# The normalised x1 written by ScalarE instead of VectorE, in a bidirectional RG-LRU layer with a sign-weight FFN

## The diff under test

The x1 pass (r1 + nm1) * rs1 moves from a DVE tensor_scalar to an ACT activation, rs1 * r1 + nmr1, with nmr1 = nm1 * rs1 in a new column of stat_sb that POOL computes right behind rstd1. On ACT, x1(j) stands behind a gelu and ahead of a norm2 in the loop, and among sq1, sq2 and norm2 in the tail.

```diff
--- before.py
+++ after.py
@@ -41,7 +41,7 @@
     vecs_sb = nc.alloc_sbuf_tensor("vecs_sb", [128, 8 * len(VEC_NAMES)], F32)
     dvec_sb = nc.alloc_sbuf_tensor("dvec_sb", [128, 24], F32)
     mhalf_sb = nc.alloc_sbuf_tensor("mhalf_sb", [128, 1], F32)
-    stat_sb = nc.alloc_sbuf_tensor("stat_sb", [128, 11 * NJ], F32)
+    stat_sb = nc.alloc_sbuf_tensor("stat_sb", [128, 12 * NJ], F32)
     psA = nc.alloc_psum_tensor("psA", [128, 2048], F32)
     psB = nc.alloc_psum_tensor("psB", [128, 2048], F32)
 
@@ -113,7 +113,7 @@
 
     def st(name, j):
         c = ["sum1", "nm1", "ssq1", "ve1", "rs1", "sum2", "nm2", "ssq2", "ve2", "rs2",
-             "nmr2"].index(name) * NJ + j
+             "nmr2", "nmr1"].index(name) * NJ + j
         return stat_sb[:, c:c + 1]
 
     def b6(j):
@@ -177,6 +177,7 @@
     s_ve2 = sem("s_ve2")
     s_rs2 = sem("s_rs2")
     s_nmr = sem("s_nmr")
+    s_nmr1 = sem("s_nmr1")
     s_o = sem("s_o")
 
 
@@ -407,12 +408,6 @@
             e.wait_ge(s_r1, j + 1)
             e.tensor_scalar_mul(st("nm1", j), st("sum1", j), -1.0 / D).then_inc(s_n1, 1)
 
-        def x1(j):
-            e.wait_ge(s_rs1, j + 1)
-            e.wait_ge(s_n1, j + 1)
-            e.tensor_scalar(x1v(j), r1_ap[j % 4], st("nm1", j), st("rs1", j),
-                            ALU.add, ALU.mult).then_inc(s_x1, 1)
-
         def scaled(i):
 
             e.wait_ge(s_p7, i + 1)
@@ -448,23 +443,19 @@
         y(8)
         r1(0)
         y(9)
-        x1(0)
         y(10)
         r1(1)
         y(11)
-        x1(1)
         scaled(0)
         y(12)
         r2(0)
         r1(2)
         y(13)
-        x1(2)
         scaled(1)
         y(14)
         r2(1)
         r1(3)
         y(15)
-        x1(3)
         scaled(2)
 
         for i in range(8):
@@ -472,23 +463,18 @@
             r2(2 + i)
             r1(4 + i)
             y(17 + 2 * i)
-            x1(4 + i)
             scaled(3 + i)
 
         r2(10)
         r1(12)
         scaled(11)
-        x1(12)
         r1(13)
         r2(11)
-        x1(13)
         r1(14)
         scaled(12)
-        x1(14)
         r2(12)
         r1(15)
         scaled(13)
-        x1(15)
         r2(13)
         scaled(14)
         r2(14)
@@ -549,6 +535,11 @@
             e.activation(x1v(j), r1_ap[j % 4], AF.Square, bias=st("nm1", j),
                          accum_out=st("ssq1", j)).then_inc(s_q1, 1)
 
+        def x1(j):
+            e.wait_ge(s_nmr1, j + 1)
+            e.activation(x1v(j), r1_ap[j % 4], AF.Identity, bias=st("nmr1", j),
+                         scale=st("rs1", j)).then_inc(s_x1, 1)
+
         def sq2(i):
             e.wait_ge(s_n2, i + 1)
             e.activation(x1v(i), f_ap[i % 4], AF.Square, bias=st("nm2", i),
@@ -566,18 +557,22 @@
         gelu(8)
         sq1(0)
         gelu(9)
+        x1(0)
         gelu(10)
         sq1(1)
         gelu(11)
+        x1(1)
         gelu(12)
         sq2(0)
         sq1(2)
         gelu(13)
+        x1(2)
         norm2(0)
         gelu(14)
         sq2(1)
         sq1(3)
         gelu(15)
+        x1(3)
         norm2(1)
 
         for i in range(8):
@@ -585,18 +580,23 @@
             sq2(2 + i)
             sq1(4 + i)
             gelu(17 + 2 * i)
+            x1(4 + i)
             norm2(2 + i)
 
         sq2(10)
         sq1(12)
         norm2(10)
+        x1(12)
         sq1(13)
         sq2(11)
+        x1(13)
         sq1(14)
         norm2(11)
+        x1(14)
         sq2(12)
         sq1(15)
         norm2(12)
+        x1(15)
         sq2(13)
         norm2(13)
         sq2(14)
@@ -765,6 +765,8 @@
 
         def rstd1(j):
             rstd(1, j, s_q1, s_ve1, s_rs1)
+            e.wait_ge(s_rs1, j + 1)
+            e.tensor_tensor(st("nmr1", j), st("nm1", j), st("rs1", j), ALU.mult).then_inc(s_nmr1, 1)
 
         def rstd2(i):
             rstd(2, i, s_q2, s_ve2, s_rs2)
```

## The program it belongs to

```python
def reference(x, ...):
    # attn(x): gelu, forward and backward RG-LRU (linear scans), projections,
    #   h = (fwd + bwd) / 2 + x;  attn = gelu(h) @ ld_W + ld_b + x
    x = layernorm(x + attn(x))                 # x1 in the kernel
    w = where(ffn_weights >= 0, 1.0, -1.0)
    y = clip((x @ w.T) * scale + bias, -100, 100)
    return layernorm(x + y)
# layernorm(v) = (v - mean) / sqrt(var + 1e-5), over the last axis (1024)
```

## Where the time went without the edit

| | us |
|---|---|
| time, median of 3 runs (lowest to highest) | 635.37 (635.29 to 637.94) |
| time of the profiled execution | 634.78 |
| its span, slowest core (all cores) | 633.1 (622.4 to 633.1) |
| busy: PE / DVE / ACT / POOL | 568.9 / 328.4 / 281.4 / 142.3 |
| x1 on DVE (L413): 16 passes, mean | 38.8, 2.424 |
| norm2 on ACT (L559), mean from 440 us on | 1.230 |
| nm2 times rs2 on POOL (L772), mean | 0.189 |

### Its profile

The page is one execution under the profiler, slowest core; times in us unless marked ns, Lnnn a source line. Parts: engine busy times, 40 slices in busy tenths (PEclk is TensorE's granted clock), DMA queues, the critical chain, the costliest instruction groups (busy, mean ns, idle before and its releaser), DMA issues.

```text
span 633.1 us, 7035 instructions; the slowest of 8 cores (622.4 to 633.1 us)
## 1 busy us (share of the span) xinstructions
PE 568.9 (90%) x2560; PEld 252.0 (40%) x2560; DVE 328.4 (52%) x284; ACT 281.4 (44%) x236; POOL 142.3 (22%) x189
## 2 busy tenths in 40 slices
PE   1879999999999999999999992789999999997960
PEld 0324444444444444444444441334444444443420
DVE  0324400002777776677777641364665666566861
ACT  3052013235776777777777710423433334342332
POOL 1105020001300000100000000423545444455542
PEclk9979999999999999999999997879999999999975
DMA  8999981002682322232230238653435664334421
GB/s 177 168 301 163 176 128 21 1 1 34 84 133 34 40 44 34 34 49 34 35 44 7 67 68 297 189 166 95 124 60 135 150 160 122 100 84 128 132 88 67
DMA packets 42306, 62.89 MB, mean 99 GB/s; under 512 B 19616, under 2 KB 19616, under 8 KB 42144
## 3 DMA queue, kind: packets, MB, share of 16 engines
q1 hardware_dynamic: 31760, 43.52, 24.2%
q0 software_dynamic: 10368, 18.88, 20.3%
q10 hardware_dynamic: 144, 0.04, 0.1%
HBM read 68.72 MB, written 8.39 MB: 122 GB/s over the span
## 4 chain that ended last, share of the span: by engine, by line
PE 74%; DMA 9%; DVE 6%; ACT 3%; issue 3%; POOL 2%; SPq 2%; DVEq 0%; POOLq 0%; ACTq 0%
PE psB L205 22%; PE psA L205 22%; PE psA L246 11%; PE psB L285 6%; PE psB L302 5%; DMA A<-x 4%; DMA A<-Wffn 4%; PE psA L196 3%; PE psB L196 3%; DVE A L413 2%; POOL A L776 1%; DVE A L433 1%; DMA A<-Wxf 1%; DVE A L405 1%; POOL stat_sb L763 1%
## 5 line engine op out<-in xcount | busy, mean ns | idle before, releaser
L205 PE MATMUL psB<-A 128*128 128x512 bf16 x640 | 141.4, 379 | 0.0
L205 PE MATMUL psA<-A 128*128 128x512 bf16 x640 | 141.4, 379 | 0.0
L246 PE MATMUL psA<-A 128*128 128x512 bf16 x448 | 102.4, 383 | 13.1 <-DVE A L398 13.1
L205 PEld LDWEIGHTS psA<-A 128*128 128x128 bf16 x640 | 62.6, 98 | 75.5
L205 PEld LDWEIGHTS psB<-A 128*128 128x128 bf16 x640 | 62.6, 98 | 75.5
L246 PEld LDWEIGHTS psA<-A 128*128 128x128 bf16 x448 | 44.1, 99 | 67.3 <-issue 15.5
L370 DVE TENSOR_TENSOR A<-A 128x2048 f32<-128x2048 f32 x16 | 36.7, 2293 | 52.1 <-ACT A L532 52.1
L285 PE MATMUL psB<-A 128*128 128x512 bf16 x240 | 57.2, 394 | 6.2 <-DVE A L405 3.8
L302 PE MATMUL psB<-A 128*128 128x512 bf16 x240 | 57.0, 393 | 5.4 <-DMA A<-A 5.4
L542 ACT ACTIVATE A<-A,dvec_sb 128x512 bf16<-128x512 f32 x32 | 22.6, 719 | 82.6 <-DVE A L398 82.5
L365 DVE TENSOR_SCALAR A<-A,dvec_sb 128x2048 f32<-128x2048 f32 x16 | 20.6, 1286 | 73.0 <-ACT A L527 72.8
(11 more groups left out here) (63 smaller groups left out, 520.2 us busy)
## 6 DMA issues: line engine op xcount, KB each, us to landing
A<-x SPq DMA_DIRECT2D x16, 512.0 KB, 11.2
A<-x SPq DMA_DIRECT2D x32, 256.0 KB, 3.6
A<-xn SPq DMA_DIRECT2D x16, 512.0 KB, 4.7
out<-A SPq DMA_DIRECT2D x16, 512.0 KB, 5.0
A<-Wffn SPq DMA_DIRECT2D x8, 512.0 KB, 9.2
A<-Wxf POOLq DMA_DIRECT2D x8, 256.0 KB, 7.9
A<-Wxb POOLq DMA_DIRECT2D x8, 256.0 KB, 11.2
A<-Wgxf POOLq DMA_DIRECT2D x8, 256.0 KB, 3.8
```

The source lines that it names most:

```text
L205: last = e.matmul(ps[:, t * 512:(t + 1) * 512], wt[:, k * 128:(k + 1) * 128], mv[:, k * 2048 + t * 512: k * 2048 + (t + 1) * 512], start=k ...
L246: mm = e.matmul(ps, a4[:, c:c + 128], hv[:, k * 2048 + t * 512: k * 2048 + (t + 1) * 512], start=d == 0 and k == 0, stop=d == 1 and k == C ...
```

## Timing with the edit

Change in run time: -0.33%.

The kernel takes 634.88 us with the change and 637.09 us without it (medians of 16 executions each, on the same chips). The ratio is 0.9967, with a 95% interval of 0.9954 to 0.9981: 2.1 us faster, between 1.2 and 2.9.

What follows compares the result with a forecast made beforehand. The matrix engine bounds the loop, and short handovers in fixed orders set the tail's end. Bias addition 1.5 us sooner plus clamp 0.4 gives -1.9, fill zero: 635.4 - 1.9 = 633.5 us, range 631.2 to 635.7.

Steps and rivals of the forecast that it cites:

- The loop is bound by PE and gives nothing: Loop: the matrix engine is busy all the time at full clock, so moving work among DVE, ACT and POOL gives nothing.
- A later x1(0) costs nothing: Fill of the loop: x1(0) may come 0.5 us later and hold the matrix engine once; put at zero.
- The way to the other side: Fill and tail: later x1(0), x1(1) and longer ScalarE queue stall PE some 5 us, about 638.7; chance of slower 0.07.
- x1(12) holds r1(13) for 1.6 us, and this is carried down: Tail: r1(13) and block 14's product, squares and rstd can come about 1.6 us sooner without x1(12) on VectorE.
- x1(13) waits on ScalarE behind the squares of r2(11): Middle of the tail: this wait eats part of the further gain; no separate size given.
- The bias addition of block 13 starts 1.5 us sooner: Tail: it starts 1.5 us sooner, x1(15) no longer in the way, though GpSimd multiplications cost 0.35 each.
- its clamp, which no longer waits for x1(15), gives 0.4 more: Tail, behind block 13's bias addition: clamp waits for x1(15) until 606.87, input there at 606.40; gain 0.4 us.
- the GpSimd multiplication: Ahead of each x1 pass: 0.19 us of work, a cost of about 0.35 us with its handover.

Runs made afterwards that it cites:

- the kernel with both operands in SBUF: Kernel before, x1 kept on VectorE but written as scalar_tensor_tensor with rs1 broadcast along the row; 638.84 us against 636.50, ratio 1.0036.

## Afterwards

### Why the prediction was right, and where its steps were off

Main cause. The change makes the kernel 2.1 us faster (0.9967, 0.9954 to 0.9981) because two passes leave VectorE's queue in the tail, x1(12) in front of r1(13) and x1(13) in front of r1(14). With only these two on ScalarE the stretch from the clamp of block 10 to the end fell from 58.83 to 56.46 us; with all sixteen, to 56.81. They stood there for 2.7 us each though the work is 0.8 us, since each started 0.2 us behind a GpSimd pass and had to wait for it. With x1 left on VectorE, but reading one operand from PSUM (its scaling left out in four blocks), it took 1.28 us beside the same GpSimd passes, and the stretch fell to 55.96 us, further than with the change. So the length of the pass beside GpSimd was the cost, not VectorE's share of the work; ScalarE, where the pass takes 1.24, is one way round it.

The Trainium skill, SBUF — State Buffer, section "SBUF: two separate sides", says that VectorE and GpSimd share one pair of ports, that it is an exclusive lock which the operation that starts first holds to its end, and that VectorE takes it in a two-port mode or, against a GpSimd operation that reads SBUF, with two inputs in SBUF. The traces here agree on who waits: x1 behind a GpSimd pass takes 2.68 us, ahead of one 0.80 while the GpSimd pass then takes 2.78 instead of 2.35, with two SBUF inputs 3.20, and with one input in PSUM 1.28. They agree less well on how long: x1(12) ends 0.56 us behind the GpSimd pass, less than the 0.81 us that it takes alone, so the recorded times do not show a wait to the very end of that pass.

Point by point:

- The loop is bound by PE and gives nothing: right. PE is busy all 20 of 20 us before and after; from the last sign pass to the clamp of block 10 the median of the cores is 156.2 us in both, and with the twelve passes of the fill and loop left on VectorE the gain was still there (0.9962).
- A later x1(0) costs nothing: right within the spread. The pass ended 0.7 us later, counted from the last sign pass, and the median of that same stretch did not grow. The way to the other side, some 5 us of stalls of PE in the fill and the tail, did not come (its sum, 633.5 plus 5, is 638.5 us and not 638.7).
- x1(12) holds r1(13) for 1.6 us, and this is carried down: half right. r1(13) came 1.2 us sooner in the change and 1.5 with block 12 alone on ScalarE, but that alone shortened the stretch by only 0.62 us, because r1(14) waited for x1(13) in any case. That x1(13) leaves VectorE is the other half of the gain, and the prediction did not name it. x1(13) alone gave nothing on most cores either (58.92): there the product of block 14 became the wait, for r1(14) and, through the sign product of block 12 that stands behind it on PE, for the bias addition of block 12. Both together gave 2.37.
- x1(13) waits on ScalarE behind the squares of r2(11), and this eats part of the gain: right. r1(14) starts 2.65 us sooner, but its squares stand behind x1(13) on ScalarE and start only 1.9 us sooner. This is part of why x1 on VectorE with an operand in PSUM did better.
- What was left out was PE's clock. After 3.08 us without work the product of block 14 took 4.9 to 5.3 us, at a granted clock of 0.68 on the slowest core; after 1.55 us, 3.61 at 1.00, on all eight cores. This returns 1.3 to 1.7 us of the product's time. Here it was worth little: at 5.30 us the product would have ended 14.57 us behind the clamp of block 10, 0.45 behind the start that r1(14) has in the change (an estimate from these rows).
- Left out too, with the opposite sign: in the change the sum pass of r2(10) starts 0.53 us after its clamp instead of 0.17, once and on all cores, and costs 0.35 us in everything behind it. It is not there when only blocks of the tail are on ScalarE. The trace names no wait for it, and its cause stays open. That these two, about 0.45 and 0.35 us, nearly cancel is luck: in the kernel with blocks 12 and 13 alone on ScalarE, where the sum pass is not late, the gain was 2.37 us and not 1.9.
- The bias addition of block 13 starts 1.5 us sooner, and its clamp, which no longer waits for x1(15), gives 0.4 more: near. They measured 1.73 and 0.36. The wait of the clamp went, but the GpSimd multiplication gives it back: from the clamp of block 12 to that of block 13 it is 9.06 us before and 9.05 after. The prediction had both in its sum, as 0.35 and 0.4.
- The forecast of 633.5 us took 1.9 off the 635.4 us of the first three runs. The difference was right within 0.2; the kernel before took 637.1 us over 16 runs, and this is why the time after is 634.9.

### What to carry to other kernels

Before a VectorE pass is moved to another engine, compare its shortest and its usual duration: 0.81 against 2.67 us says that it waits inside for a GpSimd pass, and then a form that doesn't wait may do more than the move (55.96 us against 56.81 here); another order on VectorE may too, but no run here tried one. In a tail of short passes that engines hand to each other, one wait can stand right behind another: test them together before either is called worthless (0.62 and nothing alone, 2.37 us together). And read the clock of the matrix engine behind each gap, since it can add to the gain: cutting a gap from 3.1 to 1.6 us took 1.3 to 1.7 us off the product behind it.

### What the hardware showed that I had not expected

- A scalar_tensor_tensor of 128x1024 with both inputs in SBUF takes 1.28 us alone and 3.20 beside a GpSimd pass; the same operation with one input in PSUM took 1.21 to 1.28 beside one and 1.22 without. Looking at the one in r1, I had taken the operation to be free of the wait.
- The wait goes both ways and reaches small operations. GpSimd's power on 128x1 takes 0.55 us, and 1.52 behind the sum pass of r2, which has two SBUF inputs; in the change the multiplication for x1(13) met the same and took 0.91 us instead of 0.19.
- Idle time alone did not set the clock: with 3.08 us without work in front of it, the same product took 3.61 us on one core, 4.9 to 5.3 on six and 6.51 on one, in one execution (x1(13) alone on ScalarE). In the kernel with both operands in SBUF, the gap was 3.61 us and the product took 3.61 us on two cores, 4.9 to 5.3 on four and 6.5 on two.
